# One drive in four of a selective scan made by GpSimd, with that state's decay in PSUM

## What was changed

The states are taken in groups of four, k = 0 to 3. For k = 3 the row of B no longer goes to PD: TensorE spreads it into PC in the step of k = 0, between the C of k = 0 and the C of k = 1; ScalarE copies it to `m_bs` in SBUF, between its copy of C and the exponential of k = 0; GpSimd multiplies it with dt*x into `m_db` after it has weighed state k = 0; and the scan of k = 3 reads its drive from `m_db`. Its decay goes to PD, where a small copy by ScalarE puts the zeros at the edges of the images ahead of the exponential. In the backward direction the sum of the forward direction is taken after the first two states, as before.

```diff
--- before.py
+++ after.py
@@ -122,6 +122,7 @@
         m_da = part(0, 2, 2, N)
         m_h, m_hc = part(6 * N, 2, N), part(10 * N, 2, N)
         m_y = part(12 * N, 2, N)
+        m_bs, m_db = part(4 * N, N), part(5 * N, N)
         m_z_tanh = part(12 * N, 2, N)
 
         room2 = sb("room2", [P, 10 * N])
@@ -329,6 +330,7 @@
             pool.wait_ge(sem("m_log"), 2)
             pool.wait_ge(sem("m_da_edge"), 2)
             pool.sem_inc(sem("m_hc"), 4)
+            pool.sem_inc(sem("m_db"), 1)
             pool.tensor_tensor(m_dt[:, 1], m_log[:, 1], m_exp[:, 1], ALU.add).then_inc(sem("m_dt"), 1)
             pool.wait_ge(sem("m_dt"), 2)
             pool.tensor_tensor(m_dtx[:, 1], m_dt[:, 1], m_xs[:, 1], ALU.mult).then_inc(sem("m_dtx"), 1)
@@ -341,9 +343,16 @@
                 pool.wait_ge(sem("m_summed"), n + 1)
                 pool.tensor_tensor(m_hc[:, k % 2], m_h[:, k % 2], m_cs[k], ALU.mult).then_inc(sem("m_hc"), 1)
 
-            with pool.Fori(0, 2 * DS // 4) as i:
-                for k in range(4):
-                    weigh(i * 4 + k, k)
+            def drive_here(q, d):
+                pool.wait_ge(sem("m_bs"), q + 1)
+                pool.tensor_tensor(m_db, m_dtx[:, d], m_bs, ALU.mult).then_inc(sem("m_db"), 1)
+
+            for d in range(2):
+                with pool.Fori(d * DS // 4, (d + 1) * DS // 4) as i:
+                    for k in range(4):
+                        weigh(i * 4 + k, k)
+                        if k == 0:
+                            drive_here(i, d)
 
 
             for h in range(2):
@@ -489,13 +498,23 @@
             act.wait_ge(sem("m_dt"), 2)
             act.wait_ge(sem("m_a"), 1)
 
-            def decay(n, d, k):
+            def decay(q, n, d, k):
                 act.wait_ge(sem("m_c_psum"), n + 1)
                 act.wait_ge(sem("m_hc"), n + 1)
                 act.activation(m_cs[k], PC[:, :], ACT.Copy).then_inc(sem("m_cs"), 1)
+                if k == 0:
+                    act.wait_ge(sem("m_bs_psum"), q + 1)
+                    act.wait_ge(sem("m_db"), q + 1)
+                    act.activation(m_bs, PC[:, :], ACT.Copy).then_inc(sem("m_bs"), 1)
                 act.wait_ge(sem("m_h"), n + 1)
                 lo, hi = (1, HW) if d == 0 else (0, HW - 1)
-                act.activation(m_da[:, d, k % 2].rearrange("p (b l) -> p b l", l=HW)[:, :, lo:hi],
+                decays = m_da[:, d, k % 2]
+                if k == 3:
+                    edge = HW - hi if d == 0 else HW - 1
+                    by_image = (lambda a: a.rearrange("p (b l) -> p b l", l=HW)[:, :, edge:edge + 1])
+                    act.activation(by_image(PD[:, :]), by_image(decays), ACT.Copy)
+                    decays = PD[:, :]
+                act.activation(decays.rearrange("p (b l) -> p b l", l=HW)[:, :, lo:hi],
                                m_dt[:, d].rearrange("p (b l) -> p b l", l=HW)[:, :, lo:hi],
                                ACT.Exp, scale=m_a[:].rearrange("p d s -> p (d s)")[:, bass.ds(n, 1)])\
                    .then_inc(sem("m_da"), 1)
@@ -503,7 +522,7 @@
             for d in range(2):
                 with act.Fori(0, DS // 4) as i:
                     for k in range(4):
-                        decay(i * 4 + (d * DS + k), d, k)
+                        decay(i + d * DS // 4, i * 4 + (d * DS + k), d, k)
 
             def experts(m):
                 for h in range(2):
@@ -786,24 +805,30 @@
             dve.wait_ge(sem("m_dtx"), 1)
             dve.wait_ge(sem("m_dt"), 2)
 
-            def drive(n, d, slot):
-                dve.wait_ge(sem("m_b_psum"), n + 1)
-                dve.wait_ge(sem("m_h"), n + 1)
-                dve.tensor_tensor((PA, PD)[slot][:, :], m_dtx[:, d], (PA, PD)[slot][:, :], ALU.mult)\
-                   .then_inc(sem("m_drive"), 1)
-
-            def scan(n, d, slot):
+            def drive(q, k, d):
+                bank = (PA, PD)[k % 2][:, :]
+                dve.wait_ge(sem("m_b_psum"), q * 3 + (k + 1))
+                dve.wait_ge(sem("m_h"), q * 4 + (k + 1))
+                dve.tensor_tensor(bank, m_dtx[:, d], bank, ALU.mult).then_inc(sem("m_drive"), 1)
+
+            def scan(q, k, d):
                 order = slice(None) if d == 0 else slice(None, None, -1)
-                dve.wait_ge(sem("m_da"), n + 1)
-                dve.wait_ge(sem("m_drive"), n + 1)
-                dve.wait_ge(sem("m_hc"), n + 3)
-                dve.tensor_tensor_scan(m_h[:, slot, order], m_da[:, d, slot, order], (PA, PD)[slot][:, order], 0.0,
-                                       ALU.mult, ALU.add).then_inc(sem("m_h"), 1)
-
-            def states(n, d, slots=(0, 1)):
-                for slot in slots:
-                    drive(n + slot, d, slot)
-                    scan(n + slot, d, slot)
+                bank = (PA, PD)[k % 2][:, order]
+                dve.wait_ge(sem("m_da"), q * 4 + (k + 1))
+                if k == 3:
+                    dve.wait_ge(sem("m_db"), q + 2)
+                    decays, drives = bank, m_db[:, order]
+                else:
+                    dve.wait_ge(sem("m_drive"), q * 3 + (k + 1))
+                    decays, drives = m_da[:, d, k % 2, order], bank
+                dve.wait_ge(sem("m_hc"), q * 4 + (k + 3))
+                dve.tensor_tensor_scan(m_h[:, k % 2, order], decays, drives, 0.0, ALU.mult, ALU.add).then_inc(sem("m_h"), 1)
+
+            def states(q, d, ks=range(4)):
+                for k in ks:
+                    if k < 3:
+                        drive(q, k, d)
+                    scan(q, k, d)
 
             def output(d):
 
@@ -815,13 +840,14 @@
                     dve.wait_ge(sem("m_y_sum"), n)
                     dve.scalar_tensor_tensor(y, y, 0.5, m_z[:, d, columns(h)], ALU.mult, ALU.mult).then_inc(sem("m_y"), 1)
 
-            with dve.Fori(0, DS // 2) as i:
-                states(i * 2, 0)
+            with dve.Fori(0, DS // 4) as i:
+                states(i, 0)
             dve.wait_ge(sem("m_dtx"), 2)
-            states(DS, 1)
+            states(DS // 4, 1, range(2))
             output(0)
-            with dve.Fori(1, DS // 2) as i:
-                states(i * 2 + DS, 1)
+            states(DS // 4, 1, range(2, 4))
+            with dve.Fori(DS // 4 + 1, DS // 2) as i:
+                states(i, 1)
             output(1)
             dve.wait_ge(sem("m_res"), 1)
             for h in range(2):
@@ -1241,20 +1267,27 @@
             pe.sem_inc(sem("m_summed"), 2)
             pick = cst("pick")
 
-            def spread(n, s, d, slot, first=False):
-                pe.wait_ge(sem("m_h"), n + 1)
+            def across(dst, s, d):
                 for h in range(2):
-                    last = pe.matmul((PA, PD)[slot][:, h * 512:(h + 1) * 512], pick[:, bass.ds(s, 1)].to_broadcast([P, P]),
+                    last = pe.matmul(dst[:, h * 512:(h + 1) * 512], pick[:, bass.ds(s, 1)].to_broadcast([P, P]),
                                      m_bc[:, d, h * 512:(h + 1) * 512], start=True, stop=True)
-                last.then_inc(sem("m_b_psum"), 1)
+                return last
+
+            def spread(q, k, d, first=False):
+                n, s = q * 4 + k, (q - d * DS // 4) * 4 + k
+                if k < 3:
+                    pe.wait_ge(sem("m_h"), n + 1)
+                    across((PA, PD)[k % 2], s, d).then_inc(sem("m_b_psum"), 1)
                 if first:
                     pe.wait_ge(sem("m_z"), 2)
+                elif k == 1:
+                    pe.wait_ge(sem("m_bs"), q + 1)
                 else:
                     pe.wait_ge(sem("m_cs"), n)
-                for h in range(2):
-                    last = pe.matmul(PC[:, h * 512:(h + 1) * 512], pick[:, bass.ds(s + DS, 1)].to_broadcast([P, P]),
-                                     m_bc[:, d, h * 512:(h + 1) * 512], start=True, stop=True)
-                last.then_inc(sem("m_c_psum"), 1)
+                across(PC, s + DS, d).then_inc(sem("m_c_psum"), 1)
+                if k == 0:
+                    pe.wait_ge(sem("m_cs"), n + 1)
+                    across(PC, s + 3, d).then_inc(sem("m_bs_psum"), 1)
 
             def gather(n, slot, first, last_one):
                 pe.wait_ge(sem("m_hc"), n + 5)
@@ -1265,22 +1298,21 @@
                 return last
 
 
-            for n in range(3):
-                spread(n, n, 0, n % 2, n == 0)
+            for k in range(3):
+                spread(0, k, 0, k == 0)
             for d in range(2):
-                n0 = d * DS
-                spread(n0 + 3, 3, d, 1)
+                n0, q0 = d * DS, d * DS // 4
+                spread(q0, 3, d)
                 if d == 1:
                     pe.wait_ge(sem("m_y_sum"), 2)
                 gather(n0, 0, True, False)
-                with pe.Fori(0, (DS - 4) // 2) as i:
-                    spread(i * 2 + (n0 + 4), i * 2 + 4, d, 0)
-                    gather(i * 2 + (n0 + 1), 1, False, False)
-                    spread(i * 2 + (n0 + 5), i * 2 + 5, d, 1)
-                    gather(i * 2 + (n0 + 2), 0, False, False)
```

(6 more changed lines are left out.)

## What the kernel has to compute

```python
def _mamba(x, ...):                     # once forward, once on the flipped sequence
    ...
    dt = jax.nn.softplus(dbc[..., :DT_RANK] @ dt_proj_w.T + dt_proj_b)
    Bm = dbc[..., DT_RANK:DT_RANK + D_STATE]
    Cm = dbc[..., DT_RANK + D_STATE:]
    A = -jnp.exp(A_log)
    dA = jnp.exp(dt[..., None] * A)                       # the decay
    dBu = dt[..., None] * Bm[:, :, None, :] * xs[..., None]   # the drive
    def combine(c1, c2):
        a1, b1 = c1
        a2, b2 = c2
        return (a1 * a2, a2 * b1 + b2)
    _, hs = jax.lax.associative_scan(combine, (dA, dBu), axis=1)
    y = jnp.einsum('blds,bls->bld', hs, Cm) + xs * Dvec
    ...
```

## Baseline

| | |
|---|---|
| median of three runs | 531.79 us (531.02 to 536.67) |
| profiled execution, its own time | 531.62 us |
| its span in the trace | 529.8 us |
| VectorE busy | 338.4 us (64%) |
| TensorE busy, matmul | 393.2 us (74%) |
| ScalarE busy | 170.4 us (32%) |
| GpSimd busy | 201.6 us (38%) |
| first and last scan start | 149.5 and 265.5 us |

### Profiler output for the unedited kernel

How to read it: one execution, slowest core, us unless ns; L and a number is a source line. 1 busy time by engine, 2 the same in 40 slices (tenths; PEclk the granted TensorE clock), 3 DMA queues, 4 the chain that set the end, 5 groups by cost and what they waited for, 6 DMA issues and landing times.

```text
span 529.8 us, 5023 instructions
## 1 busy us (share of the span) xinstructions
PE 393.2 (74%) x1586; PEld 217.8 (41%) x1586; DVE 338.4 (64%) x702; ACT 170.4 (32%) x271; POOL 201.6 (38%) x166
## 2 busy tenths in 40 slices
PE   3989993559469778677866996478798393756994
PEld 1379991223113223233334442154565273354442
DVE  3154416353989999999955349755456788574356
ACT  2265532017655565365501000211344100401000
POOL 5064591041566667366638002512244401230000
PEclk9999996559559999799995898555569677555998
DMA  8400000000000000000000000000000000000000
GB/s 351 175 1 1 2 1 0 0 0 1 1 0 0 0 0 0 0 0 0 1 2 0 0 0 1 1 0 0 0 1 2 0 1 1 0 0 2 0 0 20
DMA packets 1460, 7.48 MB, mean 14 GB/s; under 512 B 288, under 2 KB 672, under 8 KB 928
## 3 DMA queue, kind: packets, MB, share of 16 engines
q1 hardware_dynamic: 1440, 7.23, 3.5%
HBM read 6.96 MB, written 0.26 MB: 14 GB/s over the span
## 4 chain that ended last, share of the span: by engine, by line
PE 25%; DVE 21%; issue 7%; POOL 4%; ACT 2%; DVEq 0%; POOLq 0%; PEldq 0%
PE psum_a L1358 3%; PE psum_b L1358 3%; POOL ln_r L241 2%; DVE room L1032 2%; PE psum_d L1390 2%; DVE ln_out L739 2%; DVE ln_stats L719 2%; PE psum_a L1305 2%; DVE ln_aff L909 1%; PE psum_c L1436 1%; DVE psum_a L792 1%; DVE psum_d L792 1%; PE psum_d L1325 1%; PE psum_d L1374 1%; PE psum_c L1374 1%
## 5 line engine op out<-in xcount | busy, mean ns | idle before, releaser
L342 POOL TENSOR_TENSOR room<-room 128x1024 f32<-128x1024 f32 x32 | 75.3, 2354 | 45.8 <-DVE room L800 42.5
L1262 PE MATMUL psum_b<-room,pack_g 128*128 128x512 f32 x128 | 63.9, 625 | 5.8 <-POOL room L342 3.1
L234 POOL TENSOR_SCALAR ln_ve<-ln_mv 128x4 f32<-128x4 f32 x24 | 6.2, 259 | 140.1 <-DVE ln_mv L722 140.0
L495 ACT ACTIVATE room<-psum_c 128x1024 f32<-128x1024 f32 x32 | 32.7, 1023 | 54.9 <-PE psum_c L1255 54.8
L1305 PE MATMUL psum_a<-pack_g,ln_out 128*64 128x128 f32 (+1 forms) x48 | 13.6, 424 | 38.4 <-DVE ln_out L739 38.4
L800 DVE TENSOR_TENSOR_SCAN room<-room,psum_a 128x1024 f32<-128x1024 f32 x16 | 36.6, 2287 | 4.1 <-DVE psum_a L792 2.5
L800 DVE TENSOR_TENSOR_SCAN room<-room,psum_d 128x1024 f32<-128x1024 f32 x16 | 36.6, 2287 | 3.0 <-DVE psum_d L792 2.9
L1262 PEld LDWEIGHTS psum_b<-room,pack_g 128*128 128x128 f32 x128 | 25.1, 199 | 29.3 <-issue 17.0
L1145 PE MATMUL psum_d<-room 128*128 128x64 f32 x288 | 36.3, 269 | 0.6 <-ACT room L429 0.6
L498 ACT ACTIVATE room<-room,m_a 128x1020 f32<-128x1020 f32 x32 | 36.4, 1137 | 0.0
L273 POOL TENSOR_TENSOR room<-room 128x768 f32<-128x768 f32 x8 | 24.4, 3060 | 29.4 <-ACT room L410 14.1
(11 more groups left out here) (323 smaller groups left out, 839.8 us busy)
## 6 DMA issues: line engine op xcount, KB each, us to landing
pack_gc<-in_gc SPq DMA_DIRECT2D x1, 1593.0 KB, 13.2
pack_gm<-in_gm SPq DMA_DIRECT2D x1, 1196.0 KB, 10.0
pack_gm<-in_gm SPq DMA_DIRECT2D x1, 1192.0 KB, 15.5
pack_g<-in_g SPq DMA_DIRECT2D x1, 1095.5 KB, 6.1
pack_g<-in_g SPq DMA_DIRECT2D x1, 851.0 KB, 7.7
pack_gx<-in_gx SPq DMA_DIRECT2D x1, 640.5 KB, 3.4
out<-room SPq DMA_DIRECT2D x2, 128.0 KB, 2.5
pack_low<-in_low SPq DMA_DIRECT2D x1, 224.0 KB, 7.7
```

Source lines behind the costliest of these rows:

```text
L342: pool.tensor_tensor(m_hc[:, k % 2], m_h[:, k % 2], m_cs[k], ALU.mult).then_inc(sem("m_hc"), 1)
L495: act.activation(m_cs[k], PC[:, :], ACT.Copy).then_inc(sem("m_cs"), 1)
L1262: last = pe.matmul(PB[:, h * 512:(h + 1) * 512], ident, m_hc[:, slot, h * 512:(h + 1) * 512], start=first, stop=last_one, skip_group_check ...
```

## Forecast, written ahead of the run

VectorE set the pace, but a copy, spread, copy and exponential chain ahead of each next group's k=0 scan was to take back the removed drive's saving: 531.8 + 1.7 + 0.5 = 534.0 us, range 528.0 to 539.5.

## On the chip

Run time went up by 1.2%.

The changed kernel took 539.35 us in the median (538.79 to 543.03) against 534.01 us (531.02 to 536.67) of the kernel before beside it: 1.0123 times as long, with a 95% interval of 1.0073 to 1.0173. The median of before was 531.79 us where the prediction was made, of three of these four runs. The profiled execution took 538.93 us; its span is 536.4 us against 529.8.

A forecast was written before the change was run, and what follows sets the result against it.

The forecast's parts named there:

- within 1%: Whole kernel: time changes by no more than 1%, chance 0.72; faster by over 1% 0.10, slower by over 1% 0.18.
- VectorE sets the pace before: Where the change acts: per state VectorE needs a 1.21 us drive and a 2.29 us scan; scans start 3.60 us apart.
- a removed drive lets the next scan start at once: VectorE, one drive in four gone: scan follows scan after about 2.21 us instead of 3.60, saving 1.39 us a group.
- A chain of copy, spread, copy and exponential takes the saving back: ScalarE and PE, next group's k=0: exponential ends at 5.07 us instead of 3.27; VectorE loses 1.60 us waiting.
- GpSimd fits: GpSimd in each group: five products of 2.35 us take 11.8 of 14.6 us; scan k=3 is held back 0.3 us.
- +1.7 us: All eight groups together: a group takes 14.6 us against 14.4, so the kernel gains 1.7 us in length.
- perhaps 1 us: First group: TensorE's lower granted clock makes three spreads in the chain cost perhaps 1 us more; the sum has 0.5.
- The rival that the prediction named: Second copy's round trip overlaps the scan of k=3 and its drive more than reckoned; half the saving stays, 526 us.

## Afterwards

### Why the kernel became slower, and what the prediction had right and wrong

The main cause: B of the last state of each group of four was spread into PC and copied out of it in the step of the group's first state, and only then did it make way for the rest. ScalarE and TensorE take their work in order, so this trip (copy, spread, copy) delayed the exponential of that state and the spreads of the next. VectorE waited 16.5 us for exponentials where it had waited 1.6. With the same work kept and the trip moved to the end of the group before, the kernel took 528.34 us, 0.9889 times the kernel before (interval 0.9854 to 0.9923), where the change as made gave 1.0123 (1.0073 to 1.0173). With the trip left out it took 529.65 us, 0.9944 times. From VectorE's first drive to the start of its last scan, the traces have 118.6 us before, 123.9 as changed, 111.5 with the trip moved and 112.7 with it left out. Most of the difference between the last three is not one of the granted clock: at a full clock a group took 14.44 to 14.85 us as changed, 13.04 to 13.64 with the trip moved, and 13.12 in the second group with it left out.

Below, the groups are counted 1 to 8; the direction turns in group 5. The step k is the state's place in its group.

- The prediction was 534.0 us, range 528.0 to 539.5, with 0.72 on "within 1%". Measured were 539.35 us against 534.01 of before, a ratio of 1.0123. It had set a rise of 2.2 us on a median of 531.8, and the medians lie 5.3 us apart. That the time lies within the range, by 0.15 us, is no support for the sum. The kernel is slower, by more than the comparison is uncertain; whether by more than 1% the interval, from 1.0073, leaves open.
- VectorE sets the pace before, and a removed drive lets the next scan start at once: right. The scans of k=2 and k=3 start 2.33 us apart in the trace (173.68, 176.01) where two scans were 3.60 us apart. That saves 1.27 us; the prediction had 1.39, as it let the scan start 0.08 us ahead of the end of the one before.
- A chain of copy, spread, copy and exponential takes the saving back: right, as a mechanism. The prediction put a group at 14.6 us against 14.4. Groups at the full granted clock took 14.44 to 14.85 us. With the drive put back on VectorE and the trip left in place, groups at the full clock took 14.43 to 14.70 us as well and the kernel 540.88 us: the drive's removal bought nothing but 1.3 us in the last group.
- GpSimd fits: right in the main. It held three scans of k=3 back by up to 0.8 us, 2.2 us in all, where the prediction had 0.3 us, and as forecast most of this lay inside the wait for the exponential: without its product these waits of VectorE rose from 16.5 to 18.5 us, and the kernel took 537.88 us, still 1.0091 times the kernel before.
- The step that failed is the sum for the eight groups, "+1.7 us", with 0.5 us for TensorE's granted clock in the first group alone: the term was too small. It let the scan of k=0 wait for the trip and then counted 3.60 us to the scan of k=1 and 3.60 to that of k=2, and it took TensorE's durations from a stretch at a granted clock of 1.00 for all groups but the first. The trace has the second group at 0.89 (15.11 us) and groups 5 and 6 at 0.80 and 0.83: 19.63 + 16.43 = 36.06 us against 33.23. In group 6 the scan of k=1 started 4.90 us behind that of k=0. By starts of scans the stage lost 2.0 us ahead of the first scan, 1.5 in groups 1 to 4, 2.8 in groups 5 and 6 and 0.3 in the seventh, and gained 1.3 in the last, 5.3 in all. The forecast put into the same terms is 1.6 + 0.5 (clock), 0.8, 0.4, 0.2 and -1.4. The 0.5 us was half of the "perhaps 1 us" that the prediction named for the clock, without a reason given; together with the 1.6 us it came out about right, 2.0 us measured against 2.1.
- What the clock did there: in the second group TensorE had stood 2.30 us for the scan and 1.20 us for the copy, and the two matmuls of its next spread took 1.03 us together instead of 0.60, and the gather 3.11 us instead of 1.88. The granted clock was 0.50 there (178.30 to 181.40 us), that is 1.2 GHz instead of 2.4. The Trainium skill, "TensorE: Matmul & The Clock Gate", Part 1, says that a gate gives this engine either half or full pulses by how busy it has lately been; the trace agrees with the two levels, 0.50 here and 1.00 in the groups at a full clock. How much of the 5.3 us the clock owns is not shown: with matmuls of zeros in TensorE's idle time in six of the eight groups, the second took 14.69 us and the sixth 14.70 at 1.00, but the fifth, whose long waits at the turn were not filled, took 21.69 at 0.75, and the kernel 539.95 us.
- What the prediction did not see: the trip blocks TensorE too. With the exponential put ahead of the second copy on ScalarE, the kernel still took 539.51 us. The scan of k=0 waited no more, but the scan of k=1 did, as TensorE came to the spreads of k=1 late: in one group the gather ahead of them started at 193.56 us and they at 196.34, and that scan started 4.86 us behind the scan of k=0. The Trainium skill, "PSUM — Partial Sum Buffer", section "Engine vs sequencer instructions", says that ScalarE's queue is strictly first in, first out, and that matmuls start and complete in program order. The traces agree: these spreads start behind the gather that stands ahead of them, and in the changed kernel the exponential (180.33 us) starts behind the copy ahead of it (179.41).
- The rival that the prediction named, that half of the saving would stay (526 us) since the trip overlaps the scan of k=3, did not happen as the change was made. About so much stayed once the trip was moved ahead (528.34 us, beside 533.57 for the kernel before).
- The remaining 1 us of span (6.6 less 5.6 at the first operation behind the stage) arose later, where nothing was changed: the output projection took 6.16 us against 3.79, the granted clock in the 12.6 us there being 0.60 against 0.82.

### What to carry to other kernels

Before moving work off the pacing engine, follow what the other engines must do in its place in their own order: a wait put into the program of an engine with slack delays everything behind it, here an exponential and two spreads. A helper's trip through a single buffer belongs where both of its engines stand idle; the same operations took 528.34 us with the trip at the end of the group before and 539.35 us with it at the start of the group (0.9889 and 1.0123 of the kernel before). Take TensorE's durations at both granted clocks where a change adds stretches in which it stands.

### What the runs showed of the hardware that I had not expected

- In the changed kernel the granted clock of TensorE fell to 0.50 (178.30 to 181.40 us) after 7.5 us at 1.00 (166.5 to 174.0), behind two stands of 2.30 and 1.20 us. Elsewhere it did not fall after 1.80 and 1.20 us (191.39 and 193.62 us). With the trip left out it fell after one stand of 2.30 us (190.28 us), yet not after an equal one at 177.16 us.
- Its course differs between executions. The kernel before took 531.0 to 536.7 us, at a mean granted clock of 0.793 in the fastest run and 0.786 in the slowest. In one stretch of 30 us far ahead of the change, where no line differs, the kernel before and the one without the trip show:

```profile
30.00:60.00 30.00, 29.18 (x264) 28.29 (x263) 13.45 (x18) 18.59 (x35) 17.46 (x7) 1.00 0.01 1
```

```profile
30.00:60.00 30.00, 30.00 (x227) 27.78 (x226) 12.38 (x15) 16.93 (x31) 16.53 (x6) 0.83 0.01 1
```

The stage of the change then began 5.0 us later (152.03 against 146.99 us) in the second. Differences of a few microseconds are thus better read from the starts of scans inside the stage than from the spans.
